# Between attention and experts: an order of transfers and of small work changed, with filler matmuls in the pauses

**Profiler page.** The page is one execution under the profiler, slowest core; times in us unless marked ns, Lnnn a source line. Parts: engine busy times, 40 slices in busy tenths (PEclk is TensorE's granted clock), DMA queues, the critical chain, the costliest instruction groups (busy, mean ns, idle before and its releaser), DMA issues.

```text
span 1751.6 us, 33066 instructions
## 1 busy us (share of the span) xinstructions
PE 1666.6 (95%) x11760; PEld 1405.7 (80%) x11761; DVE 765.6 (44%) x1576; ACT 757.8 (43%) x1103; POOL 301.1 (17%) x310
## 2 busy tenths in 40 slices
PE   7999999999999999999999999829899999999986
PEld 7888888888888888888888888618687888888875
DVE  5224334334243243342442432238545456454596
ACT  3634634536446345354363453505233343332463
POOL 0001111011011110110101101122404041313143
PEclk9999999999999999999999999858999999999997
DMA  8546466475564654655646545624433344424361
GB/s 240 124 126 143 118 141 142 120 164 110 131 158 106 140 145 118 161 113 127 168 102 139 145 119 119 188 74 161 150 105 123 121 149 146 152 100 141 117 207 58
DMA packets 102287, 237.07 MB, mean 135 GB/s; under 512 B 28923, under 2 KB 31243, under 8 KB 102112
## 3 DMA queue, kind: packets, MB, share of 16 engines
q1 hardware_dynamic: 89408, 208.52, 44.0%
q0 software_dynamic: 12832, 27.88, 6.6%
HBM read 127.38 MB, written 22.05 MB: 85 GB/s over the span
## 4 chain that ended last, share of the span: by engine, by line
PE 90%; DVE 5%; issue 2%; DMA 1%; SPq 1%; POOL 0%; ACT 0%; DVEq 0%; POOLq 0%; ACTq 0%
PE ps_four L1085 15%; PE ps_four L1060 15%; PE ps_scores L1322 13%; PE ps_four L1307 13%; PE ps_scores L1120 11%; PE ps_four L1138 9%; PE ps_four L1103 5%; PE ps_four L1095 5%; DVE w_hl L723 2%; PE ps_four L1149 2%; PE ps_four L1109 1%; DVE hid_hl L989 1%; DVE hid_hl L723 1%; PE ps_four L1291 1%; DMA probs<-ctx_t 0%
## 5 line engine op out<-in xcount | busy, mean ns | idle before, releaser
L597 ACT ACTIVATE probs<-ps_scores 125x896 f32<-125x896 f32 x384 | 347.6, 919 | 147.0 <-PE ps_scores L1120 146.1
L1060 PE MATMUL ps_four<-ctx_hl,wk_hl 128*128 128x376 f32 x1488 | 300.2, 338 | 0.0
L1307 PE MATMUL ps_four<-xs_hl,w_hl 128*128 128x448 f32 (+2 forms) x1536 | 276.6, 337 | 18.3 <-issue 10.8
L1307 PEld LDWEIGHTS ps_four<-xs_hl,w_hl 128*128 128x128 f32 x1536 | 254.6, 195 | 42.8 <-issue 16.0
L1085 PE MATMUL ps_four<-wv_hl,ctx_hl 128*125 128x512 f32 x1152 | 272.5, 394 | 0.0
L1322 PE MATMUL ps_scores<-w_hl,hid_hl 128*112 128x512 f32 x1056 | 263.0, 401 | 6.5 <-DVE hid_hl L723 6.5
L1085 PEld LDWEIGHTS ps_four<-wv_hl,ctx_hl 128*125 128x125 f32 x1152 | 213.1, 185 | 52.8
L1060 PEld LDWEIGHTS ps_four<-ctx_hl,wk_hl 128*128 128x128 f32 x1488 | 246.9, 189 | 6.8 <-issue 5.4
L1120 PEld LDWEIGHTS ps_scores<-q_st,k_st 96*125 96x125 f32 x1536 | 205.1, 190 | 48.6 <-issue 35.2
L1120 PE MATMUL ps_scores<-q_st,k_st 96*125 96x224 f32 x1536 | 236.4, 282 | 5.5 <-DMA k_st<-kq_hl 4.7
L1322 PEld LDWEIGHTS ps_scores<-w_hl,hid_hl 128*112 128x112 f32 x1056 | 185.6, 178 | 61.8 <-DVE hid_hl L723 5.0
(11 more groups left out here) (128 smaller groups left out, 1360.6 us busy)
## 6 DMA issues: line engine op xcount, KB each, us to landing
k_st<-kq_hl SPq DMA_DIRECT2D x768, 93.8 KB, 2.1
w_raw<-w SPq DMA_DIRECT2D x128, 512.0 KB, 4.3
q_st<-kq_hl SPq DMA_DIRECT2D x192, 112.0 KB
ctx_raw<-ctx_t SPq DMA_DIRECT2D x32, 375.0 KB, 4.5
x_in<-x SPq DMA_DIRECT2D x16, 448.0 KB, 3.9
x_res<-x SPq DMA_DIRECT2D x16, 448.0 KB
xrows<-rows POOLq DMA_DIRECT2D x16, 448.0 KB, 3.6
out<-xn POOLq DMA_DIRECT2D x16, 448.0 KB, 8.9
```

Of the source, the lines that this page charges most:

```text
L597: nc.scalar.activation(probs[0:SP, i % PB].rearrange("p (a h) l -> p a (h l)", a=2), ps_s[0:SP, i % 2, :, 0:2 * L], ACT.Sigmoid).then_inc( ...
L1060: last = mm(bank[:, 0:HALF + 1], w_hl["k"][:, a, k, g * P:(g + 1) * P], ctx_hl[:, c, k, h * (HALF - 1):h * (HALF - 1) + HALF + 1], start=( ...
L1307: last = mm(ps_h[:, f % 4, 0:n_slots], w1_hl[:, c % 2, a, k, m * P:(m + 1) * P], xs_hl[:, d, k, 0:n_slots], start=(k == 0 and n == 0), sto ...
```

**Starting point.**

| | before |
|---|---|
| median of 3 runs | 1758.2 us (1751.92 to 1758.45) |
| profiled execution | 1753.33 us, span 1751.6 us |
| PE busy | 1666.6 us (95%) |
| DVE, ACT, POOL busy | 765.6, 757.8, 301.1 us |
| granted PE clock, mean of the span | 0.97 |
| chain that ended last | PE 90%, DVE 5%, issue 2%, DMA 1% |

**Reference program.**

```python
def xattn(query, key, value, Wq, Wk, Wv, Wo):
    q = (query @ Wq.T).reshape(B, L, H, D) * scale
    k = (key @ Wk.T).reshape(B, -1, H, D)
    v = (value @ Wv.T).reshape(B, -1, H, D)
    scores = jax.nn.sigmoid(jnp.einsum('blhd,bshd->bhls', q, k))
    o = jnp.einsum('bhls,bshd->blhd', scores, v).reshape(B, L, E)
    return o @ Wo.T

def ffn(x, W_sw, b_sw, W1, b1, W2, b2):
    ...
    probs = jax.nn.softmax(xf @ W_sw + b_sw, axis=-1)
    pmax, routes = jnp.max(probs, axis=-1), jnp.argmax(probs, axis=-1)
    xs = xf * (pmax / jax.lax.stop_gradient(pmax))[:, None]
    onehot = jax.nn.one_hot(routes, E, dtype=jnp.int32)
    pos = jnp.cumsum(onehot, axis=0) - 1
    pos_tok = jnp.take_along_axis(pos, routes[:, None], axis=1)[:, 0]
    keep = pos_tok < capacity
    ...
    h = _gelu(jnp.einsum('ecd,edf->ecf', buf, W1) + b1[:, None, :])
    expert_out = jnp.einsum('ecf,efd->ecd', h, W2) + b2[:, None, :]
    final = jnp.where(keep[:, None], gathered, xs)
    ...

x = x + xattn(layernorm(x), ctx, ctx, Wq, Wk, Wv, Wo)
x = x + ffn(layernorm(x), W_sw, b_sw, W1, b1, W2, b2)
```

**Modification.** Ahead of the experts the weight chunk 5 is loaded before the list of expert 0, not behind it. The helper that sent the rows and numbers of a sequence is split in three; in the loop their order stays. For the last sequence GpSimd sends the numbers first, then the scaled rows, then clears the result buffer, and sends the output rows behind the gather of expert 0's tokens. VectorE interleaves the statistics with the residual additions there, and places the tokens before it scales them; the output rows' final addition is a helper of its own (`finish`). TensorE runs matmuls of 448 columns on old data at six points of the passage, 72 in all; their products go to a bank that is overwritten later.

```diff
@@ -413,15 +413,16 @@
             hold(sp, scores_out, NI * B)
             load_bias(0)
             load_chunk(0, 4)
+            load_chunk(0, 5)
             hold(sp, numbered, 16 + 16 * NT * B)
             load_tokens(0)
 
             def expert(e, first=False, last=False):
 
-                for c in range(5 if first else 4, CH):
+                for c in range(6 if first else 4, CH):
+                    if c == 6 and not last:
+                        load_tokens(e + 1)
                     load_chunk(e, c)
-                    if c == 5 and not last:
-                        load_tokens(e + 1)
                 if not last:
                     for c in range(4):
                         load_chunk(e + 1, c)
@@ -455,17 +456,23 @@
             def token_rows(r):
                 return slice(r * L, (r + 1) * L) if isinstance(r, int) else bass.ds(r * L, L)
 
-            def scatter(r):
+            def send_scaled(r):
 
                 hold(pool, rows_scaled, NT * (r + 1))
                 after(pool, xrows_kept, 16 * r)
                 pool.dma_start(xrows[token_rows(r), :].rearrange("(i p) d -> p i d", p=TP), rows[:, :, 0:D]).then_inc(xrows_kept, 16)
+
+            def send_numbers(r):
+
                 hold(pool, placed, 2 * (r + 1))
                 hold(pool, numbered, 16 * NT * r + 16)
                 for i in range(NT):
                     nc.gpsimd.indirect_dma_start(
                         out=table, out_offset=bass.IndirectOffsetOnAxis(ap=slot_i[:, i:i + 1].bitcast(U32), axis=0),
                         in_=tok_i[:, i:i + 1], in_offset=None, bounds_check=T - 1, oob_is_err=False).then_inc(numbered, 16)
+
+            def send_rows(r):
+
                 hold(pool, rows_ready, NT * (r + 1))
                 after(pool, out_kept, 16 * r)
                 pool.dma_start(out[token_rows(r), :].rearrange("(i p) d -> p i d", p=TP), xn2[:]).then_inc(out_kept, 16)
@@ -484,7 +491,9 @@
                 if not last:
                     split_hi(b + 1)
                 if not first:
-                    scatter(b - 1)
+                    send_scaled(b - 1)
+                    send_numbers(b - 1)
+                    send_rows(b - 1)
 
             body(0, first=True)
             assert link.n == 2
@@ -496,9 +505,10 @@
             hold(pool, pv_out, NI * B)
             nc.gpsimd.memset(xs_in[:], 0.0).then_inc(blanked, 1)
             inverse_std(var2_ready, rstd2_ready, mv2, var2, rstd2, B - 1)
+            send_numbers(B - 1)
+            send_scaled(B - 1)
             hold(pool, scores_out, NI * B)
             nc.gpsimd.memset(res[:], 0.0).then_inc(blanked, 1)
-            scatter(B - 1)
 
             def gather(e, dst, src, index, done):
 
@@ -539,6 +549,7 @@
             hold(pool, blanked, 2)
             hold(pool, xrows_kept, 16 * B)
             gather_slots(0)
+            send_rows(B - 1)
             hold(pool, out_kept, 16 * B)
             expert(0, first=True)
             with pool.Fori(1, E - 1) as e:
@@ -877,6 +888,8 @@
                 v.tensor_tensor(slot_i[:], position, spare, ALU.add).then_inc(placed, 1)
                 v.tensor_copy(tok_i[:], token).then_inc(placed, 1)
                 link(v.tensor_scalar(token, token, float(L), None, ALU.add))
+
+            def finish(r):
                 dve.wait_ge(rows_scaled, NT * (r + 1))
                 for i in range(NT):
                     final(i).then_inc(rows_ready, 1)
@@ -964,6 +977,7 @@
                     queries(b + 1, 1)
                 if not first:
                     place_tokens(b - 1, ps_b)
+                    finish(b - 1)
                 if not last:
                     k_split(b + 1, 0, 0)
                 attended(b, 3)
@@ -1021,20 +1035,26 @@
             body(B - 1, last=True)
             split_w1(0, 0)
             split_w2(0, 0)
-            residual(B - 1, 0, (ps_b, ps_a))
-            residual(B - 1, 1, (ps_b, ps_a))
-            norm2_stats(B - 1)
+            for i in range(NT):
+                residual(B - 1, i, (ps_b, ps_a))
+                dve.wait_ge(x2_ready, 2 * (B - 1) + i + 1)
+                link(v.bn_stats(st2[:, i, :], rows[:, i, D:2 * D]))
+            link.done()
+            link(v.bn_aggr(mv2[:, 0, :], st2[:, 0, :]))
+            v.bn_aggr(mv2[:, 1, :], st2[:, 1, :]).then_inc(var2_ready, 1)
             norm2(B - 1)
             turned(B - 1, 0, ps_c, x2t_hi, x2t_lo)
             turned(B - 1, 1, ps_b, x2t_hi, x2t_lo)
             split_w1(0, 1)
             split_w2(0, 1)
             choose(B - 1, ps_a)
-            scale_tokens(B - 1)
             place_tokens(B - 1, ps_c)
-
             dve.wait_ge(counts_read, B + 1)
             v.tensor_copy(loads[:], cum[0:1, :]).then_inc(loads_ready, 1)
+            scale_tokens(B - 1)
+            link.done()
+            finish(B - 1)
+
             dve.wait_ge(probs_ready, NI * B)
             for i in range(NST):
                 v.memset(ps_y[0:TP, i, :], 0.0).then_inc(y_ready, 1)
@@ -1159,6 +1179,12 @@
                 mm(bank[0:TP, E:2 * E], one16[:], hot16[:, 0, :], start=False, stop=True)
                 mm(bank[0:TP, 2 * E:3 * E], one16[:], hot16[:, 0, :], start=True, stop=False)
                 mm(bank[0:TP, 2 * E:3 * E], one16[:], hot16[:, 1, :], start=False, stop=True).then_inc(pos_out, 1)
+
+            def keep_warm(times):
+
+
+                for _ in range(times):
+                    mm(ps_o[0:TP, 0:2 * L], o_hl[:, 0, 0, 0:TP], o_hl[:, 0, 0:2, :], start=True, stop=True)
 
             def body(b, first=False, last=False):
                 if first:
@@ -1274,12 +1300,24 @@
             pe.wait_ge(o_lo, G * B)
             project_o(r, 0, ps_b)
             project_o(r, 1, ps_a)
+            pe.wait_ge(x2_ready, 2 * r + 2)
+            keep_warm(12)
             pe.wait_ge(xn2_ready, 2 * r + 1)
             turn(xn2, 0, ps_c, x2_turned)
             pe.wait_ge(xn2_ready, 2 * r + 2)
             turn(xn2, 1, ps_b, x2_turned)
+            keep_warm(4)
             route(r, ps_a)
+            keep_warm(6)
             count(r, ps_c)
+            pe.wait_ge(placed, 2 * B)
+            with pe.Fori(0, 3):
+                keep_warm(6)
+            pe.wait_ge(numbered, 16 + 16 * NT * B)
+            keep_warm(8)
+            pe.wait_ge(tok_in, 16)
+            with pe.Fori(0, 4):
+                keep_warm(6)
 
             def turn_slots(e):
 
```

**Outcome.** The kernel now needs 1.1% more time.

The change made the kernel slower: 1778.5 us median of 4 runs (1766.9 to 1791.49), against 1758.33 us for the kernel before (4 runs, 1751.92 to 1762.35). The ratio is 1.0112, with a 95% interval of 1.0076 to 1.0147. The profiled execution took 1766.9 us, with a span of 1765.2 us against 1751.6 us; it was the fastest of the four, so the trace explains 13.6 us and not the 20 us between the medians.

What follows compares the result with a forecast made beforehand. The prediction took a serial chain between the last attention body and expert 0, not TensorE, as the bound there. Savings of 1.6 + 2.4 + 2 + 1.8 + 5 + 1.5 = 14.3 us from 1758.2 gave 1744 us, range 1734 to 1751.5.

Steps and rivals of the forecast that it cites:

- the change leaves those loops in their order: Outside the chain before expert 0, busy TensorE loops keep their order, so savings in the chain should leave the time almost whole.
- The strongest way to the slower side: Cold fillers delay gathered tokens' transposes; moved bias add and late output rows stall expert 0; near 1764 us; slower given 0.04.
- The router: Router ahead of expert 0: takes 3.26 us; fillers holding the clock should give back about 1.6 us.
- The first 48 products of expert 0: Forecast covered the first 12 products, 4.83 us at 0.40 each; with the clock held, about 2.4 us back.
- The two sets of transposes: Transposes before the router and after the gather: 2 us saved, estimated by the same ratio as router and products.
- From the choice of the expert to the slots: Placing tokens ahead of scaling: about half of 3.6 us is scaling, so 1.8 us goes.
- From the residual addition right behind the output projection to both normalised halves: Second normalisation: interleaving the two statistics and moving the result buffer's clearing away give about 1.5 us.
- the 24 behind the list: Fillers after the list's load may run at half clock, 9.6 us, and hold transposes back; nothing taken off.
- The transfers: Numbers' scatter (6.91 us behind 448 KB of scaled rows) and list load (5.34 us) become about 3.5 each: 5 us saved.
- the bias add on GpSimd: In expert 0, GpSimd waits for output rows, so its add falls later, into a VectorE-bound stretch; nothing taken off.

**Why the prediction was wrong.**

The forecast was 1744 us, faster by 0.8%; the kernel took 1778.5 us, slower by 1.1% (ratio 1.0112, interval 1.0076 to 1.0147). The prediction had given 0.04 to a slower kernel.

**The main cause: the fillers move TensorE's code.** The step that failed was "the change leaves those loops in their order. So what leaves this chain should leave the time almost whole." The order of the expert loop stayed, its place in TensorE's program did not. The 42 filler matmuls in the program push the loop back by about 90 instructions, and at its new place TensorE waits more often for instructions when it enters an expert's branch: 54 packets of instructions and not 34, a wait of 13.0 us in expert 5's stretch and one of 5.5 us in expert 3's, each followed by products that began at half clock. Over the wait in expert 5's stretch, from 1555 to 1595 us, 8 of those packets came, and before none. Expert 5 grew from 84.64 to 100.65 us and expert 3 from 67.96 to 75.82 us. This is shown, not argued. The kernel before with 44 matmuls that never run, put ahead of the expert loop so that it moves as far, took 1779.36 us against 1755.55 us, the same ratio of 1.0112, with the same 54 packets. The whole change with the loop pushed on to 256 instructions behind its old place took 1748.91 us, a ratio of 0.9953, with 35 packets. And 127 matmuls that never run, which move the loop of the kernel before by 256 instructions, cost nothing that shows (1.0004, interval 0.9982 to 1.0025).

The strongest way to the slower side was given as cold fillers, the moved bias add and late output rows. That was the wrong mechanism, with the right sign: the fillers hurt by standing in the program, not by running. With fillers on, and the loop 256 instructions further, the kernel is faster than before.

**The terms of the sum.** Most were right in size. The router went from 3.26 to 1.79 us (1.5; forecast 1.6). The first 48 products of expert 0, of which the forecast took the first 12, went from 10.00 to 7.71 us (2.3; forecast 2.4). The two sets of transposes went from 1.75 and 3.25 to 1.06 and 1.75 us (2.2; forecast 2). From the choice of the expert to the slots it took 1.87 us and not 3.87 (2.0; forecast 1.8). From the residual addition right behind the output projection to both normalised halves it took 3.87 us and not 5.91 (2.0; forecast 1.5). The clock did fall in the pauses, where 18 fillers took 6.61 us and 8 took 3.33 (0.37 and 0.42 us each), but the 24 behind the list took 5.04 us, 0.21 each, and not the 9.6 that the prediction feared: the fillers had the clock up again for the transposes and the products.

**The transfers were mis-sized.** They were to give 5 us; from the second scatter's issue to the first gather it took 12.05 us and not 13.24, so they gave 1.2. Here the failed step was to lay the scatter's 6.91 us to the 448 KB of rows ahead of it. With the numbers first it took 7.37 us, and with the rows held back until the numbers had landed, 8.09 us: the scatter is that slow alone. Only the list became shorter, 5.34 to 3.67 us, and even that is no firm gain: in the four traces with the old order the scatter took 6.91 to 10.12 us and the list 5.42 to 2.02 us, the one short where the other was long, and both together 11.9 to 12.5 us; in three traces with the numbers first both took 11.0 to 11.8 us.

**Expert 0 gave part back.** It took 44.58 us and not 43.38, although its transposes and first products were 3.8 us shorter, so about 5 us were lost in it. The prediction named the bias add on GpSimd, which now comes later, and priced it at nothing. While that add ran, for 4.66 us, a VectorE cast that takes 0.39 us otherwise took 4.74, TensorE ran dry, and its next 24 small products took 5.37 us at half clock and not 2.78. In the kernel before the add held VectorE up as well (5.61 us for an operation of 0.63), but over the 18 us behind the add TensorE's mean clock was 0.91 there, and 0.64 with the change. Small shifts seem to decide this: in the four traces with the old order the add began 11.2, 11.2, 11.4 and 11.6 us after expert 0's transposes, and expert 0 took 43.38, 43.36, 46.20 and 49.99 us, so the trace before is one of the good cases. All this is read from the traces, and no run moved the add alone. It is probably one reason why the change is worth 0.5% where the loop lies well, and not 0.8%; the transfers are the other.

**What to carry to other kernels.**

Filler instructions are not free even when they fit into a pause: they also move every loop behind them in the program. So after adding code ahead of a loop with branches, compare the count of instruction packets and the waits for "issue" in that loop before reading the time as the verdict on the idea. Two cheap controls settle it: the same number of instructions in a branch that is never taken (does the old kernel slow down as much?), and the new kernel with the loop padded on to another place. And when a slow transfer has a large one beside it, time it alone before crediting the large one with the slowness.

**What the runs showed of the hardware that was not expected.**

The Trainium skill (Runtime: NRT & Kernel Launch, "Instruction fetch mechanics") says that the instruction memory is refilled in blocks of 16 KiB, and that a taken branch to a block that isn't there waits for its fetch; the packet size agrees, and so does the wait of 12.9 us at a branch's entry in the kernel before with 44 matmuls that never run, in which four packets came (1580 to 1593 us). The same section of the Trainium skill gives TensorE 128 KiB of that memory, but also calls the memory "only 2 cache lines" of 16 KiB, with no instruction cache. The traces differ from that: the attention loop ran from 160 to 1060 us without one packet on that queue, pass after pass, so TensorE ran this loop from what it held, and the measurement decides. Which rule fixes the good places was not settled here, nor was why the wait at one entry is 1.9 us and at another 12.9.

The scatter of 224 numbers of 4 bytes took 6.9 to 10.1 us behind the attention loop, from the issue of its second half to landing (10.12 us in the kernel before with 20 matmuls that never run), although the DMA engines were idle for most of it in the trace where no rows moved beside it; within the attention loop such scatters landed in 5.5 us (the median over both halves). And with TensorE at half clock behind a wait, the wait costs more than its length: 13.03 us of waiting and 2.8 us of slower products in expert 5.
